# Source-type histogram of a four-layer graph kernel: one-hots eight edge columns wide, spread over two gather loops

## The chip, the cores and the metric

The kernel runs on one core of one Trainium2 chip. The metric is the device time of one execution in microseconds (us). The engines are TensorE (PE; its weight loads are PEld), VectorE (DVE), ScalarE (ACT), GpSimd (POOL), and SyncE (SP), which only starts transfers.

## The reference

Four graph layers follow one another over 3,125 nodes with 64 channels and 100,000 edges that are sorted by destination; after each comes a layer norm.

```python
x = _layernorm(x + L0(x, src, dst))                     # attention: exp(k[src].q[dst]), sums of v[src] by dst
x = _layernorm(x + L1(x, edge_attr_4, edge_index))      # sum, sum of squares, min and max by dst; then a GRU
x = _layernorm(x + L2(x, edge_index))                   # two rounds of h + segment_sum(h[src], dst), with MLPs
x = _layernorm(x + L3(edge_index, edge_type_9, x))
# in L3 only the last of three layers counts:
T = einsum('ne,reo->rno', x, weights[2])
m = concat([T[type, src] + bias[type], T[type + 9, dst] + bias[type + 9]])
hidden = segment_mean(m, concat([src, dst]))
```

A message of L3 depends on its node and its type alone. So the kernel needs, for each node, how many edges of each of the 9 types have it as source, and how many have it as destination. The counts by source are the **source-type histogram**: 3,125 nodes x 9 types, a count over all 100,000 edges.

## The kernel before, in words

Nodes are sorted by degree into 25 blocks of 128 (block b, lane p). The **first gather loop** (LOOP0, layer L0) and the **second** (LOOP1, layer L1) walk over the same 62 steps, in 31 pairs of one step for each of two buffers (u = 0, 1). A step holds up to 16 edge slots for each of 128 nodes of one block. For each slot that the step uses, POOL issues one indirect DMA (`gather`, L536), which fetches a row for each of the 128 nodes: 815 of them in each loop. The first loop also gathers the next step's edge records in the middle of each step (63 times).

Three things order the loops, all written by hand with semaphores:

- POOL may fill a buffer when VectorE has freed it: `L.free` starts at 2 and rises once in a step, at the end of VectorE's step in the first loop (L1543), and right after the sum of the gathered rows with the own row in the second (L1663, L1666). In the second loop POOL waits as well for a list of row indices (`lin`), which SP loads once VectorE has read the buffer (`index_used`, raised by L1663).
- VectorE starts a step when its rows have landed: L1508 in the first loop, L1663 in the second.
- All engines work their own instructions off in order.

A step of the first loop on VectorE: product with the query (L1508), score (L1511), small operations on 128x16 tiles (L1514 to L1525), twelve one-hots for the adjacency counts (L1531, `onehot`, in three groups of four, each of which waits for PE), then the weights (L1536), the sum of the step before (L1549, out of the PSUM tile `hist`, which the two buffers' sums `wsum` use), and the weighted values (L1539). PE sums the one-hots (L729) and the weighted values (L763).

A step of the second loop on VectorE: L1663 and L1667 (both operands in SBUF), L1670 (one operand is the PSUM tile `mm`), in the first 50 steps the histogram, in each even one of these also the unpacking of a tile of adjacency counts (L1681 to L1683), and then the sums, maxima and minima of the step before (L1646 to L1657).

The **histogram** is a product of one-hots. The edges stand as 125 rows of 800 columns; the source is split into its lane (`part`, 0 to 124) and a code of block and type (`code`, 0 to 224). For each column, VectorE makes `oh_lo` (125x128: lane equals `part`) and `oh_hi` (125x225: code equals `code`), each with one tensor_scalar (L1675, L1676) of an int16 ramp against one column. PE then adds the product to `hist` (L802). All 800 columns are done in the first 50 steps (HI = 25 pairs) of the second loop, 16 columns to a step in four groups of four, which use two buffers in turn. Before the first loop, `part` and `code` are worked out once (L1402 to L1410). After the second loop the histogram is copied out (L1700) and written to `cnt_tab`.

## Time and profile before

| what | us |
|---|---|
| three timed runs | 2984.52, 2991.82, 2991.82 (median 2991.82) |
| the profiled execution's own time | 2980.06 |
| its span, first to last instruction | 2978.4 |
| VectorE busy | 1818.3 (61%) |
| POOL busy | 1754.1 (59%) |
| PE matmul busy | 1715.2 (58%) |
| ACT busy | 1342.0 (45%) |
| 815 gathers of the first loop, busy | 797.3 |
| 815 gathers of the second loop, busy | 786.4 |
| 800 `oh_hi` and 800 `oh_lo`, busy (they overlap one another) | 232.8 and 217.9 |

Busy time is from an instruction's start to its end; on VectorE consecutive ones overlap a little. Idle time before a group is split by what ended it; "issue" is idle time in which the engine waited for nothing that the profile shows. Timelines give start and duration in us, counted from the span's start.

### The profile page before, as it was taken

To read this page: it belongs to the slowest core of one execution; us is meant where nothing else is said; L and a number is where in the kernel's file an instruction comes from. 1 tells how busy PE (TensorE), PEld (TensorE's weight loads), DVE (VectorE), ACT (ScalarE), POOL (GpSimd) and SP (SyncE) were. 2 spreads that over 40 slices of the span, in tenths; PEclk is the share of its full clock that TensorE was granted. 3 is DMA by queue.
4 is the path that set the end of the run, shared out by engine and by line. 5 is a ranking of instruction groups with operands and counts; after the bars stand their busy time and mean duration, and the time that the engine had idled before them with its cause. 6 is when DMAs were issued, how large, how long until landed. Compare 5 with 4: busy or idle time off the path is not lost.

```text
span 2978.4 us, 40179 instructions
## 1 busy us (share of the span) xinstructions
PE 1715.2 (58%) x8513; PEld 1128.9 (38%) x8514; DVE 1818.3 (61%) x4706; ACT 1342.0 (45%) x3804; POOL 1754.1 (59%) x1818
## 2 busy tenths in 40 slices
PE   2125555556545555564566766765566465488975
PEld 2112332333223223342344544543444345474542
DVE  6835555666444555556778888887777455512176
ACT  0013333444433434430677887886677672020132
POOL 3457777777777777721777777677777760000213
PEclk9997777787767677875676777776666777598955
DMA  5132222222222222210222222222221110164200
GB/s 138 52 77 59 58 58 62 59 63 62 59 63 61 59 62 62 62 33 21 59 58 59 70 59 62 59 66 59 58 59 45 31 27 2 76 255 143 79 1 11
DMA packets 124325, 186.41 MB, mean 63 GB/s; under 512 B 62045, under 2 KB 79154, under 8 KB 124127
## 3 DMA queue, kind: packets, MB, share of 16 engines
q0 software_dynamic: 57776, 89.59, 13.2%
q1 hardware_dynamic: 48894, 70.70, 7.3%
q10 hardware_dynamic: 17618, 25.71, 2.4%
q8 instruction: 13, 0.21, 0.0%
q14 instruction: 24, 0.20, 0.0%
HBM read 146.04 MB, written 39.84 MB: 62 GB/s over the span
## 4 chain that ended last, share of the span: by engine, by line
POOL 17%; PE 16%; issue 13%; DVE 9%; DVEq 3%; POOLq 2%; DMA 2%; ACT 1%; ACTq 0%
POOL arena L536 17%; PE mm L675 4%; PE l L871 3%; PE l L808 2%; PE l L897 1%; DVE oh_hi L1676 1%; DVE oh_lo L1675 1%; PE mm L871 1%; PE tp L659 1%; PE hist L871 1%; DMA arena<-kv_tab,rec 1%; PE mm L897 1%; POOLq L622 1%; POOLq L616 1%; PE mm L796 1%
## 5 line engine op out<-in xcount | busy, mean ns | idle before, releaser
L536 POOL DMA_INDIRECT arena<-b_tab,lin x815 | 786.4, 965 | 368.0 <-issue 247.0
L536 POOL DMA_INDIRECT arena<-kv_tab,rec x815 | 797.3, 978 | 250.6 <-issue 241.0
L729 PE MATMUL l<-arena,identB 128*128 128x512 bf16 x996 | 370.3, 534 | 464.4 <-DVE arena L1531 462.3
L1047 ACT ACTIVATE arena<-arena,lin 128x64 f32<-128x64 f32 x1984 | 479.5, 333 | 0.0
L808 PE MATMUL l<-arena,ident 128*128 128x137 f32 x1984 | 337.6, 345 | 65.8 <-ACT arena L1044 65.8
L729 PEld LDWEIGHTS l<-arena,identB 128*128 128x128 bf16 x996 | 111.1, 124 | 685.7 <-DVE arena L1531 555.3
L808 PEld LDWEIGHTS l<-arena,ident 128*128 128x128 f32 x1984 | 334.3, 254 | 77.6 <-ACT arena L1044 75.8
L802 PE MATMUL hist<-oh_hi,oh_lo 125*128 125x225 bf16 x800 | 186.9, 389 | 287.1 <-DVE oh_hi L1676 287.1
L1531 DVE TENSOR_SCALAR arena<-arena,digit 128x512 bf16<-128x512 int16 x744 | 257.5, 415 | 56.8 <-PE l L729 42.8
L1508 DVE TENSOR_TENSOR arena<-arena 128x1024 f32<-128x1024 f32 x62 | 76.0, 1225 | 331.9 <-DMA arena<-kv_tab,rec 331.9
L763 PEld LDWEIGHTS hist<-arena,ident 128*128 128x128 f32 x1984 | 231.8, 196 | 46.6 <-DVE arena L1539 46.6
L763 PE MATMUL hist<-arena,ident 128*128 128x68 f32 x1984 | 238.3, 279 | 13.4 <-DVE arena L1539 13.0
L536 POOL DMA_INDIRECT arena<-cnt_tab,infoR x25 | 26.7, 1067 | 364.5 <-DVEq L1823 357.2
L802 PEld LDWEIGHTS hist<-oh_hi,oh_lo 125*128 125x128 bf16 x800 | 86.3, 130 | 408.5 <-DVE oh_hi L1676 393.1
L1676 DVE TENSOR_SCALAR oh_hi<-codeI,hist_code 125x225 bf16<-125x225 int16 x800 | 232.8, 297 | 0.0
L1675 DVE TENSOR_SCALAR oh_lo<-laneI,hist_part 125x128 bf16<-125x128 int16 x800 | 217.9, 275 | 0.0
L989 ACT ACT_TABLE_LOAD x31 | 39.8, 1283 | 365.3 <-DVEq L1526 365.3
L1663 DVE TENSOR_TENSOR arena<-arena 128x1024 f32<-128x1024 f32 x62 | 76.2, 1229 | 190.8 <-DMA arena<-b_tab,lin 177.8
L998 ACT ACTIVATE arena<-T,digit,negdigit 128x512 bf16<-128x512 f32 x248 | 188.3, 806 | 8.6
L995 ACT ACTIVATE T<-arena,negcode 128x512 f32<-128x512 int16 x248 | 164.5, 710 | 4.3
L796 PE MATMUL mm<-Wslots,eaT 48*128 48x512 f32 x248 | 124.6, 623 | 48.8 <-ACT eaT L1036 43.3
L1044 ACT ACTIVATE arena<-arena 128x1024 f32<-128x1024 f32 x62 | 66.4, 1071 | 174.3 <-DVE arena L1670 174.3
(382 smaller groups left out, 2694.8 us busy)
## 6 DMA issues: line engine op xcount, KB each, us to landing
arena<-at_tab SPq DMA_DIRECT2D x50, 800.0 KB, 5.7
at_tab<-T ACTq DMA_DIRECT2D x25, 800.0 KB, 3.4
arena<-kv_tab,rec POOLq DMA_INDIRECT x815
arena<-b_tab,lin POOLq DMA_INDIRECT x815
at_pack<-arena SPq DMA_DIRECT2D x25, 256.0 KB, 2.1
T<-at_pack SPq DMA_DIRECT2D x25, 256.0 KB
lin_tab<-lin ACTq DMA_DIRECT2D x62, 64.0 KB, 1.6
lin<-lin_tab SPq DMA_DIRECT2D x62, 56.0 KB
```

The source lines that it names most:

```text
L536: return pool.indirect_dma_start(dst, None, table, offs(ap=index, axis=0))
L729: last = pe.matmul(l3[:, 0, :], identB[:], hot[:, j], start=False, stop=True, skip_group_check=True)
L763: last = pe.matmul(wsum[u], ident[:], weighted[u][:, s], start=(s == 0), stop=(s == SLOTS - 1))
L796: last = pe.matmul(mm[:, j, :], eaT[u], Wslots[:, 8 * j:8 * j + 8].rearrange("p s c -> p (s c)"), start=True, stop=True)
L802: last = pe.matmul(hist[:, 0:NB * R], oh_lo[:, q % 2, j], oh_hi[:, q % 2, j], start=False, stop=True, skip_group_check=True)
L808: last = pe.matmul(l3[:, u, 0:2 * C + R], ident[:], hh[u][:, s], start=(s == 0), stop=(s == SLOTS - 1))
L995: act.activation(distance[k], colI, ACT.Abs, bias=negcode[u][:, j + k:j + k + 1])
L998: last = act.activation(onehotA[:, j + k], distance[k], ACT.Relu, scale=negdigit[u][:, j + k:j + k + 1], bias=digit[u][:, SLOTS - 4 + j + ...
L1047: last = act.activation(dst[:, s], hh[u][:, s, 0:C], ACT.Identity, bias=bias[:, s:s + 1])
L1531: last = ts(onehot[:, (u + q) % 2, j], colI, G[u][:, s, 2 * C:2 * C + 1], digit[u][:, s:s + 1], op0=ALU.is_equal, op1=ALU.mult)
L1675: ts(oh_lo[:, q % 2, j], laneI[0:ROW], part[:, t], None, op0=ALU.is_equal)
L1676: last = ts(oh_hi[:, q % 2, j], codeI[0:ROW], code[:, t], None, op0=ALU.is_equal)
```

## The change

`oh_lo` and `oh_hi` are now made eight columns at a time, by one tensor_tensor each. The columns are the innermost dimension: the output is 125 x 128 x 8 or 125 x 225 x 8 in bf16. The first operand is the ramp with every value repeated eight times, also in bf16 (`lane_of`, `code_of`, made by a copy once before each loop, since the place that they lie in is used by others in between). The second is eight columns of `part` or `code`, now bf16 too (`partB`, `codeB`), read again for each of the 128 or 225 values. PE takes its operands out of these tiles with a step of eight elements. The 800 columns are spread over the first 50 steps of both loops, eight to a step. In the first loop they stand behind the twelve one-hots and ahead of the wait for the exponentials. `wsum` moves from the `hist` tile to two banks of `l3`, since `hist` now adds up during the first loop. The loops of PE and VectorE over the first gather are each split into one over 25 pairs with the histogram and one over the rest without.

```diff
-        oh_lo = sb("oh_lo", [ROW, 2, 4, P], BF16)
-        oh_hi = sb("oh_hi", [ROW, 2, 4, NB * R], BF16)
+        oh_lo = sb("oh_lo", [ROW, 2, P, 8], BF16)
+        hots = lambda v: v[0:ROW].bitcast(BF16).rearrange("p (c j) -> p c j", j=8)
+        oh_hi = [[hots(T1[:, 1024 + 900 * u:1924 + 900 * u]) for u in range(2)],
+                 [hots(arena[:, o:o + 900]) for o in (1120, 25400)]]
+        lane_of = [hots(arena[:, o:o + 512]) for o in (22860, 12768)]
+        code_of = [hots(arena[:, o:o + 900]) for o in (20474, 3140)]
...
-        wsum = [hist[:, 0:C + HEADS], hist[:, 256:256 + C + HEADS]]
+        wsum = [l3[:, 1, 0:C + HEADS], l3[:, 2, 0:C + HEADS]]
...
+            def count_types(n, g, u):
+                pe.wait_ge(hist_oh, g + 2)
+                for j in range(8):
+                    last = pe.matmul(hist[:, 0:NB * R], oh_lo[:, u, :, j], oh_hi[n][u][:, :, j],
+                                     start=False, stop=True, skip_group_check=True)
+                last.then_inc(hist_mm, 1)
...
                     with pe.If(new > 0):
                         transpose_counts(finished(word))
+                    if with_hist:
+                        count_types(0, 2 * i + u, u)
...
-                for q in range(4 if with_hist else 0):
-                    pe.wait_ge(hist_oh, 8 * i + 4 * u + q + 2)
-                    for j in range(4):
-                        last = pe.matmul(hist[:, 0:NB * R], oh_lo[:, q % 2, j], oh_hi[:, q % 2, j],
-                                         start=False, stop=True, skip_group_check=True)
-                    last.then_inc(hist_mm, 1)
+                if with_hist:
+                    count_types(1, 2 * i + u + 2 * HI, u)
...
-            stt(out=code, in0=code, scalar=float(R), in1=htyp, op0=ALU.mult, op1=ALU.add)
+            stt(out=codeB, in0=code, scalar=float(R), in1=htyp, op0=ALU.mult, op1=ALU.add)
+            dve.tensor_copy(partB, part)
+            d()
+            dve.tensor_copy(lane_of[0], bc(laneI[0:ROW], 8))
+            dve.tensor_copy(code_of[0], bc(codeI[0:ROW], 8))
             d().then_inc(hist_oh, 1)
...
+            def type_hots(n, g, t, u):
+                dve.wait_ge(hist_mm, g + 1)
+                cols = bass.ds(t, 8)
+                tt(oh_lo[:, u], lane_of[n], bm(partB[:, cols], P), ALU.is_equal)
+                tt(oh_hi[n][u], code_of[n], bm(codeB[:, cols], NB * R), ALU.is_equal).then_inc(hist_oh, 1)
...
                     last.then_inc(oh_ready, 1)
+                if with_hist:
+                    type_hots(0, 2 * i + u, 8 * (2 * i + u), u)
                 dve.wait_ge(exp_ready, 2 * i + u + 1)
...
             dve.memset(accS, 0.0)
+            dve.tensor_copy(lane_of[1], bc(laneI[0:ROW], 8))
+            dve.tensor_copy(code_of[1], bc(codeI[0:ROW], 8))
             begin_loop(LOOP1, windows=False)
...
-                for q in range(4 if with_hist else 0):
-                    dve.wait_ge(hist_mm, 8 * i + 4 * u + q + 1)
-                    for j in range(4):
-                        t = bass.ds(16 * (2 * i + u) + 4 * q + j, 1)
-                        ts(oh_lo[:, q % 2, j], laneI[0:ROW], part[:, t], None, op0=ALU.is_equal)
-                        last = ts(oh_hi[:, q % 2, j], codeI[0:ROW], code[:, t], None, op0=ALU.is_equal)
-                    last.then_inc(hist_oh, 1)
+                if with_hist:
+                    type_hots(1, 2 * i + u + 2 * HI, 8 * (2 * i + u) + 16 * HI, u)
```

## Rows read from the trace of the kernel before

**Rows 1.** The page, busy share of the span in 40 slices.

```profile
DVE  6835555666444555556778888887777455512176
POOL 3457777777777777721777777677777760000213
```

**Rows 2.** Groups of instructions on POOL (busy us, mean ns; idle before, releasers).

```profile
L536 POOL DMA_INDIRECT arena<-kv_tab,rec x815 | 797.3, 978 | 250.6 <-issue 241.0 <-DMA rec<-rec_tab,win 7.0 <-DVEq L1465 2.5
L536 POOL DMA_INDIRECT arena<-b_tab,lin x815 | 786.4, 965 | 368.0 <-issue 247.0 <-DVEq L1465 108.5 <-DMA lin<-lin_tab 12.5
```

**Rows 3.** Waits of POOL, window 1850:2016 (us in total, times, longest).

```profile
POOL arena L536 <- DMA lin<-lin_tab: 11.6, 4, 5.0
```

**Rows 4.** Waits of VectorE for rows: the first loop, then its window 515:760.

```profile
DVE arena L1508 <- DMA arena<-kv_tab,rec: 331.9, 62, 17.0
...
DVE arena L1508 <- DMA arena<-kv_tab,rec: 47.9, 16, 4.0
```

**Rows 5.** Windows of L536 alone: stretch, length, POOL busy (count), PEclk, DMA share, GB/s.

```profile
1420.00:1850.00 430.00, 326.87 (x338) 0.70 0.23 62
1850.00:2016.00 166.00, 118.49 (x122) 0.72 0.23 62
2016.00:2275.00 259.00, 196.34 (x205) 0.68 0.21 57
2285.00:2450.00 165.00, 123.56 (x130) 0.71 0.15 30
```

**Rows 6.** Timeline of POOL and VectorE, end of a step of the first loop.

```profile
218.79 0.95 POOL L536 DMA_INDIRECT rec<-rec_tab,win  x1 [0.30 <-issue]
218.84 0.22 DVE L1536 TENSOR_TENSOR arena<-expd,mask 128x64 f32<-128x64 f32 x1
219.26 1.23 DVE L1539 TENSOR_TENSOR arena<-arena 128x1024 f32<-128x1024 f32 x1
220.04 1.27 POOL L536 DMA_INDIRECT arena<-kv_tab,rec  x1 [0.30 <-issue]
```

**Rows 7.** Timeline of POOL and VectorE, second loop, three places.

```profile
1507.54 1.23 DVE L1663 TENSOR_TENSOR arena<-arena 128x1024 f32<-128x1024 f32 x1 [1.59 <-DMA arena<-b_tab,lin]
1507.59 1.99 POOL L536 DMA_INDIRECT arena<-b_tab,lin  x1 [0.31 <-issue]
...
2300.57 1.22 DVE L1670 TENSOR_TENSOR arena<-arena,mm 128x1024 f32<-128x1024 f32 x1 [0.15 <-issue]
2301.54 0.94 POOL L536 DMA_INDIRECT arena<-b_tab,lin  x1 [0.30 <-issue]
```

**Rows 8.** Timeline, a step of the second loop: a gather and the first one-hot.

```profile
1424.66 0.94 POOL L536 DMA_INDIRECT arena<-b_tab,lin  x1 [0.30 <-issue]
1424.83 0.25 DVE L1675 TENSOR_SCALAR oh_lo<-laneI,hist_part 125x128 bf16<-125x128 int16 x1
```

**Rows 9.** Groups of instructions on VectorE; the last is the one cast before the loops.

```profile
L1676 DVE TENSOR_SCALAR oh_hi<-codeI,hist_code 125x225 bf16<-125x225 int16 x800 | 232.8, 297 | 0.0
L1675 DVE TENSOR_SCALAR oh_lo<-laneI,hist_part 125x128 bf16<-125x128 int16 x800 | 217.9, 275 | 0.0
L1539 DVE TENSOR_TENSOR arena<-arena 128x1024 f32<-128x1024 f32 x62 | 76.0, 1226 | 4.6
...
147.57 0.58 DVE L1406 CAST hist_part<-arena 125x800 f32<-125x800 int32 x1
```

**Rows 10.** Timeline, ahead of the first loop (first row) and the second loop's first gather.

```profile
156.80 0.18 DVE L1416 CAST small<-infoR 128x25 f32<-128x25 int32 x1 [5.20 <-DMA infoR<-own_tab]
...
1402.15 0.94 POOL L536 DMA_INDIRECT arena<-b_tab,lin  x1 [108.50 <-DVEq L1465]
```

**Rows 11.** Timeline of the shortest stretch of the first loop, then the histogram's four matmuls.

```profile
711.23 1.23 DVE L1508 TENSOR_TENSOR arena<-arena 128x1024 f32<-128x1024 f32 x1 [0.91 <-DMA arena<-kv_tab,rec]
716.63 4.86 PE L729 MATMUL l<-arena,identB 128*128 128x512 bf16 x12 [4.43 <-DVE arena L1531]
...
1892.06 0.94 PE L802 MATMUL hist<-oh_hi,oh_lo 125*128 125x225 bf16 x4 [2.93 <-DVE oh_hi L1676]
```

More of the change, by code:

```diff
@@ L190, in build @@
         negrel = sb("negrel", [P, R])
-        oh_lo = sb("oh_lo", [ROW, 2, 4, P], BF16)
-        oh_hi = sb("oh_hi", [ROW, 2, 4, NB * R], BF16)
-        part = sb("hist_part", [ROW, NROW])[:]
-        code = sb("hist_code", [ROW, NROW])[:]
+        oh_lo = sb("oh_lo", [ROW, 2, P, 8], BF16)
[4 more added lines that the diff above has]
+        code_of = [hots(arena[:, o:o + 900]) for o in (20474, 3140)]
+        part = at(24000, ROW, NROW)
+        code = at(24800, ROW, NROW)
+        partB = sb("hist_part", [ROW, NROW], BF16)[:]
+        codeB = sb("hist_code", [ROW, NROW], BF16)[:]
         htyp = at(22650, ROW, NROW, dt=I32)
@@ L743, in _ @@
             pe.wait_ge(oh_ready, 1)
+            pe.wait_ge(hist_oh, 1)
+            pe.matmul(hist[:, 0:NB * R], zerosb[:, 0:P], zerosb[:, 0:NB * R], start=True, stop=True)
             clear_counts()
+            def count_types(n, g, u):
[4 more added lines that the diff above has]
+                last.then_inc(hist_mm, 1)
             pe.matmul(wsum[1], zerosb[:, 0:P], zerosb[:, 0:C + HEADS], start=True, stop=True)
@@ L748, in _, with step0 @@
             pairs = pe.value_load(totI[0:1, 0:1], min_val=HI + 1, max_val=STEPS // 2 - 8)
-            with pe.Fori(0, pairs) as i:
-                for u in range(2):
+            def step0(i, u, with_hist):
+                if True:
                     word = pe.value_load(stepW[0:1, bass.ds(2 * i + u, 1)], min_val=0, max_val=WMAX)
@@ L766, in _ @@
                         transpose_counts(finished(word))
+                    if with_hist:
+                        count_types(0, 2 * i + u, u)
+            with pe.Fori(0, HI) as i:
+                for u in range(2):
+                    step0(i, u, True)
+            with pe.Fori(HI, pairs) as i:
+                for u in range(2):
+                    step0(i, u, False)
             pe.wait_ge(ohA_ready, 2 * pairs + 1)
@@ L812, in _ @@
             pe.wait_ge(w_diag, 1)
-            pe.wait_ge(hist_oh, 1)
-            pe.matmul(hist[:, 0:NB * R], zerosb[:, 0:P], zerosb[:, 0:NB * R], start=True, stop=True)
             pe.matmul(l3[:, 1, 0:2 * C + R], zerosb[:, 0:P], zerosb[:, 0:2 * C + R], start=True, stop=True).then_inc(
@@ L1499, in _ @@
             dve.wait_ge(col_ready, 1)
+            d().then_inc(hist_mm, 2)
             d().then_inc(oh_summed, 2)
@@ L1502, in _, with step0 @@
             d().then_inc(oh_ready, 1)
-            def step0(i, u):
+            def type_hots(n, g, t, u):
[3 more added lines that the diff above has]
+                tt(oh_hi[n][u], code_of[n], bm(codeB[:, cols], NB * R), ALU.is_equal).then_inc(hist_oh, 1)
+            def step0(i, u, with_hist):
                 blk = step_head(LOOP0, i, u)
@@ L1551, in _ @@
             pairs = dve.value_load(totI[0:1, 0:1], min_val=HI + 1, max_val=STEPS // 2 - 8)
-            with dve.Fori(0, pairs) as i:
+            with dve.Fori(0, HI) as i:
                 for u in range(2):
-                    step0(i, u)
+                    step0(i, u, True)
+            with dve.Fori(HI, pairs) as i:
+                for u in range(2):
+                    step0(i, u, False)
             dve.wait_ge(LOOP0.rec_landed[0], 16 * (pairs + 1))
@@ L1698, in _ @@
             d().then_inc(edges_counted, 1)
-            dve.wait_ge(hist_mm, 8 * HI + 2)
+            dve.wait_ge(hist_mm, 4 * HI + 2)
             dve.tensor_copy(histo[:], hist[:, 0:NB * R]).then_inc(hist_done, 1)
```

1 line of the change is left out of this document (removed).

## The prediction

> **What bounds the kernel now.** I read the slices first. Through both gather loops POOL stands at 7 tenths while VectorE goes from 4 or 5 in the first to 8 in the second [rows 1]. Seven tenths is POOL's ceiling: a gather takes 0.95 to 0.98 us and the next starts 0.30 us later, for no cause that the profile shows (241.0 us before the 815 gathers of the first loop, 247.0 in the second) [rows 2]. So 1.25 us per gather is the pace of both loops (797.3 + 250.6 = 1048 us for the first's 815, 786.4 + 368.0 - 108.5 = 1046 for the second's), and only what delays a gather counts.
>
> Two things delay one. First a **wait**. The first loop has none that matters. The second has 12.5 us for the index list, which SP loads only once VectorE has read the buffer [rows 2]; 11.6 of it, in 4 waits of up to 5.0 us, falls in 1850 to 2016, where VectorE is the slower engine [rows 3]. In the first loop VectorE waits for its rows instead: 331.9 us over 62 steps, 5.4 a step, and 47.9 over 16 steps, 3.0 a step, in the fastest stretch, 515 to 760 [rows 4].
>
> Second a **hold**, which is easy to miss because it is booked as busy time. An undisturbed gather takes 0.94 us. One that starts while VectorE runs a tensor_tensor with both operands in SBUF takes longer: L1539 runs from 219.26 to 220.49, the gather of 220.04 takes 1.27, so it was held for 0.33, that is until 0.12 us before L1539's end [rows 6]. The gather of 1507.59, 0.05 us into L1663 (to 1508.77), takes 1.99: held for 1.05, again to 0.12 before the end. Beside L1670, of the same size but with one operand in PSUM, a gather takes 0.94 [rows 7]. The rule that I take: a gather starting within such an operation waits until 0.12 us before its end, one already running isn't touched.
>
> The Trainium skill speaks against this change too: its page SBUF — State Buffer, section "Who interferes with whom", has a VectorE instruction with two SBUF inputs contend with a GpSimd instruction that reads SBUF. The trace agrees on what is held; the page also lets the first to start shut out the other for the whole instruction, and there L1539, started 0.47 us into a gather and still 1.23 long, disagrees.
>
> **The change part by part.** The sum is against the profiled execution, 2980.06 us.
>
> *Price of the new operations.* No two-operand instruction on 2-byte data stands in the trace. Upper bound: L1539, 1024 elements in 1.226 us, about 0.16 + 1.04 ns an element. Lower: the one-hots of today, with one tensor operand of 2 bytes, where 97 more elements (L1676 against L1675) cost 22 ns, 0.23 an element. Between lies the cast L1406, 800 elements in 0.58: 0.52 ns [rows 9]. It moves as many bytes per element on its read side as two 2-byte operands do, so I take it: `oh_lo` (1024) 0.69 us, `oh_hi` (1800) 1.10, together 1.7 with their overlap of 0.08.
>
> In a sentence of its own: the Trainium skill's page VectorE: DVE Perf Modes, section "Mode 2×_1P — pack two bf16 into one 32-bit read", lets a tensor_tensor on 16-bit tensors of step 1 do two elements a cycle, and no run here shows one yet.
>
> *VectorE's load.* Second loop: 16 pairs of small operations were booked with 9.0 us a step (450.7 over 50 steps; they overlap) [rows 9]; 1.7 us takes their place. First loop: 1.7 more on a mean slack of 5.4, and 3.0 in the fast stretch. The shortest slack, 0.91 [rows 11], turns into a lateness of some 0.4 us, since the hold below lengthens POOL's step too; POOL is a whole buffer ahead, so I cost it at nothing (0 to 2 us). Behind the new pair wait L1536, L1549 and L1539, and behind these the buffer's release; its cover is the same slack.
>
> *Waits for the index list* in the second loop go: 11.6 - 4 x 0.305 = **-10.4 us**.
>
> *Old holds in the second loop.* With VectorE late, L1663 and L1667 start at any phase of a gather; when it waits for rows, they start right behind a gather's start and hold little. Mean gather: 0.967, 0.971 and 0.958 us in the three stretches with histogram, 0.950 in the one without [rows 5]. Brought to 0.950: 338 x 0.0167 + 122 x 0.0208 + 205 x 0.0073 = **-9.7 us** (bounds 0 and -14).
>
> *New holds, first loop.* The last of the twelve one-hots ends so that L1536 starts 0.05 us behind a gather's start (218.84 against 218.79) [rows 6]. `oh_lo` would stand there: 0.05 to 0.74, with `oh_hi` from 0.66 to 1.76. The next gather, at 1.25, falls into `oh_hi` and is held until 1.64: 0.39. L1539 then starts at 2.10, the next gather at 2.89, again 0.79 into it, so its old hold of 0.32 stays. 50 x 0.39 = **+19.5 us**.
>
> *New holds, second loop.* The first one-hot starts 0.17 behind a gather (1424.83 against 1424.66) [rows 8]. `oh_lo` 0.17 to 0.86, `oh_hi` 0.78 to 1.88, the gather at 1.25 is held until 1.76: 0.51. 50 x 0.51 = **+25.5 us**.
>
> For the range: at 0.23 ns both are over by 0.94 and 1.06, ahead of the gather at 1.25, and hold nothing. At 0.45 ns `oh_hi` ends at 1.56 and 1.68, the holds are 0.19 and 0.31, together +25. At 1.04 ns `oh_lo` takes 1.23 and `oh_hi` 2.03: in the first loop `oh_hi` starts 0.05 ahead of the gather at 1.25 and holds it as in rows 7, 1.86 us; should the gather slip in before it, the following one is held 0.61; in the second loop 0.70.
>
> *Set-up.* The copies of the ramps before the first loop (1.8 us) and of `part` (0.6) lie in VectorE's wait of 5.20 us for `infoR` [rows 10]: nothing, at most 1 us if they hold one of the scatters that fill it. Before the second loop POOL stands idle until VectorE's start of the loop (108.50, released by L1465) [rows 10], so there the two copies count in full: 0.69 + 1.10 = **+1.8 us** (3.3 at 1.04 ns).
>
> *PE.* Four of the histogram's matmuls take 0.94 us [rows 11], eight 1.9. In the first loop they follow the weighted sums and end before the next step's one-hots: PE still idles 4.43 us before those in the shortest stretch [rows 11]. Even at double the time, for the step of eight elements, 3.8 fits: nothing (0 to 3 us). Clearing `hist` and the move of `wsum` cost nothing: PE and the one VectorE read of 68 columns are not waited for.
>
> Sum: -10.4 - 9.7 + 19.5 + 25.5 + 1.8 = **+26.7 us**, so 3006.8 against 2980.06. The median of the runs, 2991.82, lies 11.8 above the profiled execution. I carry the difference over to it: **3018.5 us**, slower by 0.9%. A measurement of this kernel can tell about 0.3%, 9 us, from no change.
>
> **Rivals.**
>
> *A. The wide operations don't hold the gathers* (at 0.23 ns an element they end too early; or 2-byte operands, or the repeated row, take no hold): then only the relief of the second loop is left: -10.4 - 9.7 + 1.8 = -18.3, 2973.5 us, faster. Its place is the gather that starts inside `oh_hi`; it decides in its favour below a mean hold of 0.09 us per step. For it: the slack of VectorE [rows 4] and that the trace has no such operation. Against: every long SBUF pair that a gather fell into held it, within 0.01 us of the same rule [rows 6, 7]. Chance 0.17.
>
> *B. The operations run at one element per 1.04 ns* and the change doesn't get the rate it is laid out for. Holds of 0.61 to 1.86 and 0.70 a step: 30 to 93 and 35 us, with set-up 3.3 and the gains, +49 to +111: 3041 to 3103 us. For it: every tensor_tensor in the trace runs so [rows 9]. Against: the cast's 0.52. Chance 0.13.
>
> *C. About no change*: the holds come to 10 to 27 us and are paid back by the gains (0.45 ns gives +25 and with it +6.7 in all): -9 to +9, 2983 to 3001 us. Chance 0.12.
>
> **How the numbers follow.** The forecast has 0.58, with a range of its own of 3001 to 3038 (holds 0.15 us a step off either way, old holds 0 to -14, small terms 3). Faster by over 0.3% is A, 0.17; within 0.3% is C, 0.12; slower is the forecast and B, 0.71. A range from 2970 to 3050 takes in A, C and the forecast, and leaves out most of B.
>
> **What would show it.** Right: the gathers' mean rises to about 1.00 us in the first loop (0.978 + 19.5/815) and 0.98 to 0.99 in the second, with one gather a step at 1.3 to 1.5 us beside `oh_hi`; the new groups have means near 0.69 and 1.10 us; the wait for `lin` is gone; POOL's 0.30 between gathers stays. Wrong: gathers beside `oh_hi` at 0.94 us (A), means of 1.2 and 2.0 us (B), VectorE's wait for rows in the first loop near zero with POOL waiting on L1543, which I left out, or PE's wait ahead of L729 gone.

## The result and the profile after

The changed kernel takes **3039.64 us** (median of 9 runs, 3029.87 to 3050.95) against 2985.70 us for the kernel before in 10 runs on the same chip: **1.0184 times** as long, 95% interval 1.0165 to 1.0202. The forecast was 3018.5 and slower by 0.9%; it is slower by 1.8%. The sign was right, and so was the main cause, gathers held by the new pair; the change was twice as large as forecast. The profiled execution is at the top of its runs: 3050.59 us, span 3048.9.

The slices, as [rows 1]:

```profile
DVE  6836656666645555556556566664555555513176
POOL 3457777777677777750677777777777770000213
PEclk9985666666655557785577777776667677598965
```

VectorE is at 5 or 6 tenths in both loops, POOL still at 7: the load was evened out, and the ceiling stayed where it was. Then the groups, POOL's as [rows 2] and the new ones where [rows 9] stood; busy us, mean ns, idle before, releasers:

```profile
L542 POOL DMA_INDIRECT arena<-b_tab,lin x815 | 806.4, 989 | 359.3 <-issue 247.5 <-DVEq L1487 110.3 <-DMA lin<-lin_tab 1.5
L542 POOL DMA_INDIRECT arena<-kv_tab,rec x815 | 825.3, 1013 | 268.0 <-issue 248.1 <-DVEq L1574 12.2 <-DMA rec<-rec_tab,win 5.2
...
L542 POOL DMA_INDIRECT rec<-rec_tab,win x63 | 66.4, 1053 | 34.7 <-issue 18.9 <-DVEq L1494 15.8
...
L757 PE MATMUL hist<-arena,oh_lo 125*128 125x225 bf16 x400 | 170.5, 583 | 250.6 <-DVE arena L1531 250.6
```

The second loop's gathers got 806.4 - 786.4 = 20.0 us longer; the wait for `lin` fell from 12.5 to 1.5, that for the loop's start grew from 108.5 to 110.3. The first loop's gathers got 28.0 longer (the 63 of `rec`, 59.6 before, another 6.8), and their idle time rose by 17.4, of which 12.2 waits for VectorE to free the buffer (L1574), a releaser that [rows 2] doesn't have; the rest is booked under "issue", up to 4.8 us at once.

The two new instructions (duration ns min/median/max):

```profile
L1530 DVE TENSOR_TENSOR oh_lo<-arena,hist_part x100: 671/683/687, 200.6 to 2330.0; 125x1024 bf16<-125x1024 bf16 x100
...
L1531 DVE TENSOR_TENSOR arena<-arena,hist_code x50: 1087/1090/1096, 1480.2 to 2330.6; 125x1800 bf16<-125x1800 bf16 x50
```

0.683 and 1.09 us (1.083 in the first loop), forecast 0.69 and 1.10. And a hold of the kind forecast, in a quiet step of the second loop (timeline of VectorE and POOL):

```profile
1515.68 0.94 POOL L542 DMA_INDIRECT arena<-b_tab,lin  x1 [0.31 <-issue]
1515.85 0.68 DVE L1530 TENSOR_TENSOR oh_lo<-arena,hist_part 125x1024 bf16<-125x1024 bf16 x1
1516.45 1.09 DVE L1531 TENSOR_TENSOR arena<-arena,hist_code 125x1800 bf16<-125x1800 bf16 x1
1516.93 1.42 POOL L542 DMA_INDIRECT arena<-b_tab,lin  x1 [0.30 <-issue]
```

`oh_lo` starts 0.17 behind a gather, the next gather takes 1.42 instead of 0.94: held by 0.48, where 0.51 was forecast.

**Where the 70.5 us between the two profiled spans lie.** From the first gather's start to the last one's end the first loop takes 1178.5 us instead of 1126.4 (+52.1, `rec` included), the second 1055.4 instead of 1045.9 (+9.5). Ahead of the first loop it is +0.9, between them +1.8, behind them +6.2 (536.5 against 530.3; it is 530 to 538 in all kernels below, so this is scatter). For each gather I took what it lasts above 0.944 us as its hold, put it to the VectorE instruction that was running 0.06 us after its start (of two that overlap, the later), and took idle time above 0.305 us as wait:

| us | before | after | difference |
|---|---|---|---|
| first loop, holds by `oh_lo`, `oh_hi` | - | 7.6, 22.9 | +30.5 |
| first loop, weighted values (L1539, now L1570) | 19.2 | 14.8 | -4.4 |
| first loop, adjacency one-hots (L1531, now L1560) | 4.4 | 10.2 | +5.8 |
| first loop, others, above all L1508 (now L1537) | 4.5 | 7.3 | +2.8 |
| first loop, waits | 2.0 | 19.4 | +17.4 |
| second loop, holds by `oh_lo`, `oh_hi` | - | 1.0, 22.9 | +23.9 |
| second loop, other holds | 17.1 | 13.1 | -4.0 |
| second loop, waits | 11.2 | 0.8 | -10.4 |

The second loop went as forecast but for one term, the old holds. The first lost 52 where 19.5 were forecast. Its gathers met the pair in three ways. In 22 of the 50 steps one started 0.6 us into `oh_hi`, as forecast, and was held 0.36. In 10 it started 0.27 into `oh_hi` and was held 0.82, to the end of `oh_hi`, where the forecast's rule (to 0.12 ahead of the end) gives 0.69. In 14 it started within `oh_lo` (11) or within the last one-hot ahead of it (3), and was held until `oh_hi` ended, 1.1 to 1.8 us. The longest:

```profile
741.10 2.75 POOL L542 DMA_INDIRECT arena<-kv_tab,rec  x1 [0.30 <-issue]
```

It starts 0.22 us into the last one-hot; `oh_lo` follows at 741.21, and `oh_hi` ends at 742.90. The three gathers of this kind stand in the table under L1560, with 5.4 of its 10.2 us, but most of that is the pair's. The waits are the other new thing in the first loop. VectorE's and PE's waits in the first loop (us in total, times, longest), to be set beside [rows 4]:

```profile
DVE arena L1537 <- DMA arena<-kv_tab,rec: 252.5, 52, 16.8
DVE arena L1560 <- PE l L735: 93.1, 62, 6.1
...
PE l L735 <- DVE arena L1560: 139.2, 56, 20.5
PE l L779 <- DVE arena L1570: 99.9, 58, 2.1
```

The kernel before, same view:

```profile
DVE arena L1531 <- PE l L729: 42.8, 62, 0.7
...
PE l L729 <- DVE arena L1531: 462.3, 65, 21.3
```

VectorE's slack fell by 79.4 us (331.9 to 252.5), 1.6 a step, close to the 1.7 costed. Part of that is luck: VectorE also waits 50.3 us more for PE (93.1 against 42.8), and a loop that is 52.1 us longer gives about as much back. But PE's slack ahead of the one-hot counts fell from 462.3 to 139.2, and VectorE now waits up to 6.1 us for PE. One of the worst steps, in the lines that matter:

```profile
706.62 1.23 DVE L1570 TENSOR_TENSOR arena<-arena 128x1024 f32<-128x1024 f32 x1
707.89 5.57 PE L779 MATMUL l<-arena,ident 128*128 128x68 f32 x32 [2.14 <-DVE arena L1570]
...
713.25 3.40 PE L757 MATMUL hist<-T,oh_lo 125*128 125x225 bf16 x8
...
722.97 1.38 DVE L1560 TENSOR_SCALAR arena<-arena,digit 128x512 bf16<-128x512 int16 x4 [5.61 <-PE l L735]
724.26 0.68 DVE L1530 TENSOR_TENSOR oh_lo<-arena,hist_part 125x1024 bf16<-125x1024 bf16 x1
724.50 2.40 POOL L542 DMA_INDIRECT arena<-kv_tab,rec  x1 [0.30 <-issue]
...
728.38 0.94 POOL L542 DMA_INDIRECT arena<-kv_tab,rec  x1 [1.47 <-DVEq L1574]
```

PE idles 2.14 us for the weighted values, which VectorE now makes after the pair; PE then needs 5.57 us for the weighted sums and 3.4 for the histogram, so the next step's counts are late, VectorE stands 5.61 us, and the buffer comes free late. Besides, a gather that started within `oh_lo` took 2.40 us: it was held through `oh_hi` too. Before the change such a group took 3.79 us, in the step just ahead of [rows 11], which is two steps further on in the loop:

```profile
707.54 3.79 PE L763 MATMUL hist<-arena,ident 128*128 128x68 f32 x32
```

Over the 50 steps the idle time ahead of this group has a median of 2.14 us (1.28 to 2.14) where it was 0.09 (0 to 0.53), and the group itself one of 5.87 us (3.79 to 7.10) where it was 3.79 (3.72 to 4.13).

**The theories.** (1) Holds by the wide pair cost some 54 us in both loops (some 60 with the three gathers above). (2) PE's path through a step of the first loop grew too long, and this makes the waits: by the matmuls' step of eight elements (2a), or by the idle time that the pair puts ahead of the weighted sums, after which they run slowly (2b). Rival: VectorE's added load alone makes the waits, whatever PE does.

### The profile page after: what moved, and what is told of

Read it like the earlier page. It is cut to its first block, busy times and chain, and to the rows that moved or that the text cites. A ratio compares the mean times of both kernels' runs of the same rounds, so it can differ in the third digit from the quotient of the medians.

```text
span 3048.9 us, 37112 instructions
## 1 busy us (share of the span) xinstructions
PE 2024.0 (66%) x8513; PEld 1304.0 (43%) x8514; DVE 1698.1 (56%) x3311; ACT 1344.0 (44%) x3804; POOL 1809.0 (59%) x1818
## 3 DMA queue, kind: packets, MB, share of 16 engines
q0 software_dynamic: 57776, 89.59, 13.1%
## 4 chain that ended last, share of the span: by engine, by line
POOL 19%; PE 15%; issue 12%; DVE 6%; ACT 4%; POOLq 2%; DMA 2%; DVEq 1%; ACTq 0%; SPq 0%
POOL arena L542 19%; PE mm L681 4%; PE l L889 3%; ACT arena L1065 2%; PE l L915 1%; PE l L829 1%; PE tp L665 1%; PE hist L889 1%; PE mm L889 1%; DMA arena<-kv_tab,rec 1%; POOLq L628 1%; PE mm L915 1%; PE mm L821 1%; POOLq L622 1%; PE hist L757 1%
## 5 line engine op out<-in xcount | busy, mean ns | idle before, releaser
L542 POOL DMA_INDIRECT arena<-b_tab,lin x815 | 806.4, 989 | 359.3 <-issue 247.5
L542 POOL DMA_INDIRECT arena<-kv_tab,rec x815 | 825.3, 1013 | 268.0 <-issue 248.1
L735 PE MATMUL l<-arena,identB 128*128 128x512 bf16 x996 | 381.3, 547 | 141.4 <-DVE arena L1560 139.2
L829 PE MATMUL l<-arena,ident 128*128 128x137 f32 x1984 | 364.6, 364 | 69.1 <-ACT arena L1062 69.1
L779 PE MATMUL l<-arena,ident 128*128 128x68 f32 x1984 | 343.7, 355 | 99.9 <-DVE arena L1570 99.9
L829 PEld LDWEIGHTS l<-arena,ident 128*128 128x128 f32 x1984 | 367.4, 273 | 96.2 <-ACT arena L1062 79.1
L779 PEld LDWEIGHTS l<-arena,ident 128*128 128x128 f32 x1984 | 332.8, 266 | 133.9 <-DVE arena L1570 133.9
L757 PE MATMUL hist<-arena,oh_lo 125*128 125x225 bf16 x400 | 170.5, 583 | 250.6 <-DVE arena L1531 250.6
L1560 DVE TENSOR_SCALAR arena<-arena,digit 128x512 bf16<-128x512 int16 x744 | 257.1, 415 | 107.4 <-PE l L735 93.1
L1698 DVE TENSOR_TENSOR arena<-arena 128x1024 f32<-128x1024 f32 x62 | 76.6, 1235 | 371.2 <-DMA arena<-b_tab,lin 368.6
L1537 DVE TENSOR_TENSOR arena<-arena 128x1024 f32<-128x1024 f32 x62 | 76.0, 1226 | 253.3 <-DMA arena<-kv_tab,rec 252.5
L757 PEld LDWEIGHTS hist<-arena,oh_lo 125*128 125x128 bf16 x400 | 53.8, 148 | 371.9 <-DVE arena L1531 296.6
L757 PE MATMUL hist<-T,oh_lo 125*128 125x225 bf16 x400 | 170.0, 582 | 0.0
L889 PE MATMUL l<-arena 128*128 128x192 bf16 (+1 forms) x750 | 97.8, 294 | 57.5 <-DVEq L1829 38.8
```

Of the source, the lines that this page charges most:

```text
L542: return pool.indirect_dma_start(dst, None, table, offs(ap=index, axis=0))
L735: last = pe.matmul(l3[:, 0, :], identB[:], hot[:, j], start=False, stop=True, skip_group_check=True)
L757: last = pe.matmul(hist[:, 0:NB * R], oh_lo[:, u, :, j], oh_hi[n][u][:, :, j], start=False, stop=True, skip_group_check=True)
L779: last = pe.matmul(wsum[u], ident[:], weighted[u][:, s], start=(s == 0), stop=(s == SLOTS - 1))
L829: last = pe.matmul(l3[:, u, 0:2 * C + R], ident[:], hh[u][:, s], start=(s == 0), stop=(s == SLOTS - 1))
L889: last = pe.matmul(conv_banks[k][:, 0:w], atL[k][:, cols(t)], parts[:, t].rearrange("p k c -> p (k c)"), start=(t == 0), stop=(t == NB - 1))
```

## The experiments

The diffs are shortened and are against the changed kernel. The experiments ran on three chips, on which the kernel before had medians of 2986.87 (1 to 4), 2984.35 (5 to 7 and 9) and 2987.41 us (8 and 10); the ratios are to these.

**1. `pe_dense`: the matmuls read 128 and 225 adjacent elements, the one-hots are made as before.** The products then pair other elements, so the source counts aren't the reference's; nothing else changes.

```diff
-  pe.matmul(hist, oh_lo[:, u, :, j], oh_hi[n][u][:, :, j], ...)
+  pe.matmul(hist, flat(oh_lo[:, u])[:, 128*j:128*(j+1)], flat(oh_hi[n][u])[:, 225*j:225*(j+1)], ...)
```

> The changed kernel, but TensorE takes each of its eight pairs of operands as a run of neighbouring elements out of the same tiles instead of with a step of eight; the counts of types are not those of the reference. Theory (the step of eight makes TensorE slow, and TensorE bounds the first loop's short steps): the eight matmuls of a step fall from 3.4 to 4 us to about 1.9, their mean from 0.58 to about 0.40, the granted clock of the first loop comes back from 0.60-0.65 to above 0.70, POOL's 17 us of waits in the first loop go, and the time is 3015 to 3025 us against 3039.6. Rival (the matmuls are slow because the granted clock is low, whatever the step): means stay near 0.58 and the time stays within 6 us of 3040. The holds of gathers stay in both.

3022.9 us, ratio 1.012 (1.0103 to 1.0137).

```profile
L757 PE MATMUL hist<-arena,oh_lo 125*128 125x225 bf16 x400 | 84.4, 392 | 275.3 <-DVE arena L1532 275.3
...
L542 POOL DMA_INDIRECT arena<-kv_tab,rec x815 | 810.5, 994 | 250.6 <-issue 238.6 <-DMA rec<-rec_tab,win 9.4 <-DVEq L1488 2.5
```

With the step of eight a matmul lasts 583 ns instead of 392. Matmuls overlap one another, so what a step pays is read from the group's busy time: 170.5 / 50 = 3.4 us against 84.4 / 50 = 1.7, twice the time. Without it POOL's idle time in the first loop is back at 250.6, to the tenth what it was before: VectorE's load is the same as in the changed kernel, so the rival falls. The weighted sums stay slow (median 0.421 us a matmul), so this alone makes no wait. The holds stay, as does the second loop (1056.4 us).

**2. `psum_operand`: the wide pair reads its eight values from PSUM instead of SBUF.** These aren't the edges' values, so the source counts aren't the reference's; the matmul that clears `hist` is widened to cover them. The pair's durations stay (0.68 and 1.08 us).

```diff
-  tt(oh_lo[:, u], lane_of[n], bm(partB[:, cols], P), ALU.is_equal)
+  tt(oh_lo[:, u], lane_of[n], bm(hist[0:ROW, 256:260].bitcast(BF16), P), ALU.is_equal)   # oh_hi alike
```

> The changed kernel, but the eight repeated values that both wide comparisons read come out of eight unused 2-byte places in PSUM instead of SBUF; the one-hots, and so the counts of types, are not those of the reference. Theory (a gather is held by an operation with both operands in SBUF): the two operations still take 0.68 and 1.08 us, gathers beside them take 0.94, the mean gather falls from 1.013 to about 0.98 in the first loop and from 0.989 to about 0.95 in the second, 45 to 50 us in all; TensorE's part stays, so the time is about 2992 us. Rival (the gathers are slowed by VectorE's writing, or by the load on memory, not by the second operand): the means and 3040 stay. A third way: PSUM makes the operations slower (1.2 and 2.0 us), then VectorE gets late in the first loop and the time is 3000 to 3020.

3021.86 us, ratio 1.0122 (1.01 to 1.0144).

```profile
L542 POOL DMA_INDIRECT arena<-kv_tab,rec x815 | 811.2, 995 | 276.8 <-issue 253.1 <-DVEq L1575 15.4 <-DMA rec<-rec_tab,win 5.8
...
L542 POOL DMA_INDIRECT arena<-b_tab,lin x815 | 785.5, 964 | 360.4 <-issue 247.3 <-DVEq L1487 109.6 <-DMA lin<-lin_tab 3.5
```

In the second loop the holds fall from 37.0 to 16.1 us and the loop from 1055.4 to 1036.3: the forecast's mechanism, shown with little but the operand's home changed. (The Trainium skill says that a VectorE instruction "with at most one SBUF input", outside the modes that use two ports for one tensor, does not contend with GpSimd: SBUF — State Buffer, section "Who interferes with whom". The runs agree for this pair: 0.6 us of holds by it are left in the second loop.) In the first loop the pair's holds go as well, but the weighted values' hold is 25.8 instead of 14.8, since gathers that are no longer delayed meet L1571 at a worse phase, and the waits are 28.2: the loop gets only 12 us shorter, where the pair's holds were 30.5. That PE's path makes these waits too is shown by experiment 6, where they fall to 3.0. The time is 30 us above the 2992 that I expected.

**3. `narrow_split`: the change's split over both loops alone**, eight columns a step, with sixteen of the narrow instructions of before, and with `part`, `code` and the adjacent one-hots as they were.

```diff
-  tt(oh_lo[:, u], ...); tt(oh_hi[n][u], ...)
+  for q in range(2):
+      for j in range(4):
+          ts(oh_lo[:, q, j], laneI, part[:, c], None, op0=ALU.is_equal)
+          ts(oh_hi[:, q, j], codeI, code[:, c], None, op0=ALU.is_equal)
```

> The kernel before, with its narrow one-hots and neighbouring operands for TensorE, but spread over both loops, eight columns to a step, in two groups of four. It computes the whole reference. Theory (spreading is good, wide two-operand comparisons and stepped operands are what cost): no hold beside the histogram, TensorE's eight matmuls in 1.9 us, the second loop's 11 us of waits and 10 us of old holds gone, so 2965 to 2972 us against 2985.7. Rival (VectorE's 2.9 us more per step of the first loop, on a slack of 3.0 in its fast stretch, makes the buffers late): the first loop gains waits of 10 to 25 us, and the time is 2978 to 2995.

3034.24 us, ratio 1.0146 (1.0128 to 1.0164), far above both of the times that I had expected. The split with narrow operations costs nearly as much as the whole change, in part by other ways. The first loop takes 1172.1 us. PE's matmuls are dense here (0.391), yet idle ahead of the weighted sums it is longer, 3.43 us, and they need 7.09:

```profile
432.81 1.23 DVE L1564 TENSOR_TENSOR arena<-arena 128x1024 f32<-128x1024 f32 x1
432.92 1.93 POOL L536 DMA_INDIRECT arena<-kv_tab,rec  x1 [0.30 <-issue]
434.09 7.09 PE L774 MATMUL l<-arena,ident 128*128 128x68 f32 x32 [3.43 <-DVE arena L1564]
```

Waits are 25.7; VectorE's load is larger here too, and no run parts its share from PE's. L1564 alone holds 33.3 us: the sixteen move it to a phase at which a gather starts 0.11 behind it. In the second loop the narrow ones hold gathers as well, 14.4 us in all, which the forecast's rule of two SBUF operands had left out:

```profile
2149.65 1.58 POOL L536 DMA_INDIRECT arena<-b_tab,lin  x1 [0.30 <-issue]
2149.68 0.27 DVE L1524 TENSOR_SCALAR oh_hi<-codeI,hist_code 125x225 bf16<-125x225 int16 x1
2149.87 0.24 DVE L1523 TENSOR_SCALAR oh_lo<-laneI,hist_part 125x128 bf16<-125x128 int16 x1
2150.03 0.27 DVE L1524 TENSOR_SCALAR oh_hi<-codeI,hist_code 125x225 bf16<-125x225 int16 x1
```

Each lasts a quarter of a microsecond, but they overlap, and the gather gets in only when the row ends: held 0.64, to 2150.29.

**4. `wide_second`: the wide instructions alone**, all of the histogram in the second loop, two pairs a step.

```diff
-  type_hots(0, 2 * i + u, 8 * (2 * i + u), u)       # first loop: none
-  type_hots(1, 2 * i + u + 2 * HI, 8 * (2 * i + u) + 16 * HI, u)
+  for q in range(2):
+      type_hots(1, 4 * i + 2 * u + q, 16 * (2 * i + u) + 8 * q, q)
```

> The wide comparisons all in the second loop, sixteen columns to a step as two pairs of operations, the first loop without any, wsum still in l3. It computes the whole reference. Theory: the first loop goes back to the time of before (gathers 0.978, no waits, clock above 0.70), the second keeps the relief of 20 us and pays two holds a step, 0.5 to 1.0 us: 25 to 50 us. About 2995 to 3015 us. Rival (moving wsum out of the hist bank is part of the first loop's loss): the first loop stays longer than before by more than 5 us.

3037.52 us, ratio 1.0163 (1.0146 to 1.018). The first loop is back at 1129.2 us (before 1126.4) although `wsum` is in its new bank: that move costs nothing, as forecast. The second takes 1091.7: 38.2 of holds by the pairs, and 24.0 of waits for `lin`, as VectorE waits 108.1 us for PE:

```profile
L542 POOL DMA_INDIRECT arena<-b_tab,lin x815 | 819.7, 1006 | 386.1 <-issue 248.0 <-DVEq L1486 114.1 <-DMA lin<-lin_tab 24.0
```

Its wait, 1400 to 2330:

```profile
DVE arena L1702 <- PE mm L819: 108.1, 33, 4.8
```

The matmuls for 16 columns take PE 6.6 us a step, so PE is the late one, and VectorE's shorter work gives `lin` nothing. This is what my 2995 to 3015 us left out; I had expected the holds alone.

**5. `half_width`: four of each eight columns.** Half the columns aren't counted; PE still issues eight matmuls, the four columns twice.

```diff
-  cols = bass.ds(t, 8);  tt(oh_lo[:, u], lane_of[n], ...)
+  cols = bass.ds(t, 4);  tt(oh_lo[:, u, :, 0:4], lane_of[n][:, :, 0:4], ...)   # oh_hi alike
```

> The changed kernel, but each pair of wide comparisons makes only the first four of its eight columns, and TensorE multiplies these four twice; half of the columns are left out of the count. Theory (a gather is held only if it starts inside one of the two operations, and both start right behind a gather's start): the pair lasts about 0.95 us and is over before the next gather starts, so the holds beside it go altogether, 54 us in the two loops together (30 in the first, 24 in the second), not half of them; with VectorE 0.8 us a step shorter the waits of the first loop shrink a little. 2975 to 2990 us. Rival (the holds go with the time that two-operand operations run): 27 us go, about 3010 us.

2967.5 us against 2984.35 us, ratio 0.995 (0.9932 to 0.9968), a little faster than before and below the 2975 to 2990 that I expected.

```profile
419.25 0.95 POOL L542 DMA_INDIRECT rec<-rec_tab,win  x1 [0.30 <-issue]
419.30 0.41 DVE L1530 TENSOR_TENSOR oh_lo<-arena,hist_part 125x512 bf16<-125x512 bf16 x1
419.64 0.61 DVE L1531 TENSOR_TENSOR T<-arena,hist_code 125x900 bf16<-125x900 bf16 x1
420.50 0.94 POOL L542 DMA_INDIRECT arena<-kv_tab,rec  x1 [0.30 <-issue]
420.60 1.22 DVE L1570 TENSOR_TENSOR arena<-arena 128x1024 f32<-128x1024 f32 x1
...
421.87 3.79 PE L779 MATMUL l<-arena,ident 128*128 128x68 f32 x32 [0.94 <-DVE arena L1570]
```

The pair runs from 0.05 to 1.00 behind a gather's start, so the gather at 1.25 finds nothing to be held by; L1570, which starts 0.10 into that gather, is over 0.07 behind the next one's start. The first loop has 14.6 us of holds, fewer than the 28.1 of before, though it does more. PE idles 0.94 us here (0.15 to 1.40 over the steps, median 1.05), and the weighted sums stay at 3.79.

**6. `dense_psum`: edits 1 and 2 together** (source counts not the reference's).

> The changed kernel with both: TensorE reads neighbouring elements, and the repeated values of both comparisons lie in PSUM; the counts of types are not those of the reference. Theory (stepped operands and two operands in SBUF are the two costs, and they are separate): the second loop takes 1036 us as with the PSUM operand alone, the first has no waits of POOL and some 10 us of holds more than before, by L1570 and L1538 at a less kind phase: 2990 to 3000 us, against 3022 with either one alone. Rival (VectorE's 1.7 us more per step of the first loop is a cost of its own): the waits of 26 us that the PSUM kernel has in the first loop stay by more than half, above 3005 us.

2994.47 us against 2984.35 us, ratio 1.0025 (1.001 to 1.004). Of the changed kernel's excess of 1.8% about 0.25% is left (0.1 to 0.4), most of it in the weighted values' hold (36.4 us in the first loop, 19.2 before). Waits are 3.0 and 2.0. The pair's second SBUF operand and PE's step of eight together account for the slowdown.

**7. `one_matmul`: one of the eight matmuls a step**, seven of eight columns not counted.

```diff
-  for j in range(8):
+  for j in range(1):
```

> The changed kernel with one of the eight histogram matmuls of each step; seven of eight columns are left out of the count. Theory (TensorE's time in a step bounds the first loop's short steps, by the matmuls' step of eight and by the lower granted clock that comes with it): no waits of POOL in the first loop, granted clock there above 0.74, the weighted sums' matmuls back from 0.42 to 0.28 us, time as with dense operands or a little less, 3012 to 3022 us. Rival (the first loop's clock falls for another reason, such as the sums' move to another bank): clock below 0.70 and weighted matmuls near 0.36 us as in the kernel with dense operands.

3019.8 us, ratio 1.0104 (1.0074 to 1.0134). POOL's first-loop idle time is 250.6, but the weighted sums' matmuls are as slow as with all eight, where I had expected 0.28 us and a clock above 0.74; over 180 to 1400 us it is 0.65. The rows of these matmuls between 200 and 1100 us (duration ns min/median/max), in this kernel, the changed kernel, the kernel before, `half_width` and `pair_behind` (experiment 8):

```profile
L779 PE MATMUL l<-arena,ident x1536: 275/421/482, 204.8 to 1086.5; 128*128 128x68 f32 x192
```
```profile
L779 PE MATMUL l<-arena,ident x1504: 274/421/483, 203.9 to 1099.2; 128*128 128x68 f32 x188
```
```profile
L763 PE MATMUL hist<-arena,ident x1585: 258/275/422, 201.5 to 1100.0; 128*128 128x68 f32 x199
```
```profile
L779 PE MATMUL l<-arena,ident x1600: 274/275/426, 203.1 to 1090.5; 128*128 128x68 f32 x178
```
```profile
L779 PE MATMUL l<-arena,ident x1531: 247/275/421, 203.0 to 1099.9; 128*128 128x68 f32 x192
```

So neither the histogram's matmuls nor their load make them slow, and 2b stands beside 2a. The move of the sums to another bank, the rival that I had named, doesn't either: `wide_second` has it too, and a group there takes 3.79 us.

**8. `pair_behind`: the wide pair behind the weighted values** instead of ahead of them.

```diff
+  # behind L1570 and the buffer's release
+  if with_hist:
+      type_hots(0, 2 * i + u, 8 * (2 * i + u), u)
```

> The changed kernel, but in the first loop the pair of wide comparisons stands behind the weighted values and the release of the buffer instead of ahead of them; the whole reference is computed. Theory (the pair ahead of the weighted values leaves TensorE idle for 2.1 us before the weighted sums, and these then run at the lower granted clock): the idle time before them goes back below 1 us, their matmuls from 0.42 to 0.28 us, a step's 32 from 5.2-7.1 to 3.8 us, the first loop's clock from 0.66 to above 0.70; its 19 us of waits shrink below 5, its holds stay within 10 us of 63: 3015 to 3027 us. Rival (the clock falls because the loop holds more work for TensorE): matmuls stay at 0.42 and the clock below 0.68.

3032.57 us against 2987.41 us, ratio 1.0154 (1.0139 to 1.0169): outside what I expected. The median matmul is 275 ns again (row above), the granted clock over 180 to 1400 us is 0.73 where the changed kernel has 0.66 and the kernel before 0.75, and VectorE waits 42.8 us for PE, as before. So the slow sums come from where the pair stands (2b), and the waits are gone, although PE still has its step of eight. The waits thus need 2a (they go in `pe_dense` and `one_matmul`) and probably 2b as well; but here the buffer is also released before the pair, which alone helps POOL, and no run parts the two. But the pair costs more at its new place (timeline of a step):

```profile
434.39 0.69 DVE L1530 TENSOR_TENSOR oh_lo<-arena,hist_part 125x1024 bf16<-125x1024 bf16 x1 [0.26 <-issue]
435.00 1.09 DVE L1531 TENSOR_TENSOR T<-arena,hist_code 125x1800 bf16<-125x1800 bf16 x1
435.26 1.65 POOL L542 DMA_INDIRECT arena<-kv_tab,rec  x1 [0.30 <-DMA rec<-rec_tab,win]
```

A gather starts 0.26 into `oh_hi` and is held 0.71; it is so in all 50 steps, 35.1 us.

**9. `two_places`: four columns in each of two places of a step**, the whole histogram: one set where the change has it, the other in the first loop at the head of the step and in the second behind the sums of the step before. The pairs are as short as in `half_width`, and PE's step is four elements.

```diff
+  type_hots(0, g, 8 * g, u, 0)        # head of the step
   ...
-  type_hots(0, g, 8 * g, u)           # before the weighted values
+  type_hots(0, g, 8 * g, u, 1)
```

> A version that computes the whole reference: pairs of four columns, one pair where the change has it and one in a time in which VectorE is idle (first loop: ahead of the wait for rows; second loop: behind the sums of the step before), so that each pair, 0.95 us, can lie between two starts of gathers; TensorE reads with a step of four. Theory: the pair at the old place holds nothing; the second holds something at a phase that isn't set by a gather, 0.1 to 0.3 us, 10 to 30 us in all; TensorE's step of four costs less than that of eight. 2985 to 3015 us. Rival (holds depend on total time, not on phase): about as the change, 3030 to 3040 us.

3012.04 us, ratio 1.0083 (1.0062 to 1.0104). The first loop takes 1121.3 us, 5 less than before the change. The second takes 1074.9 with 34.2 us of waits for `lin`. PE's waits in it, 1450 to 2100:

```profile
PE hist L759 <- DVE arena L1534: 280.7, 75, 6.0
```

With the second set ahead of the sums PE stands waiting for VectorE, and VectorE for the sums; experiment 10 tests this.

**10. `two_places_late`: the same, but in the second loop PE takes the second set behind its sums.**

```diff
-  count_types(1, 2 * i + u + 2 * HI, u)
+  count_types(1, 2 * i + u + 2 * HI, u, (0,))
   ...                                  # the sums of the step
+  count_types(1, 2 * i + u + 2 * HI, u, (1,))
```

> As two_places, but in the second loop TensorE takes the second four columns behind the sums, not ahead of them, so that it doesn't wait there for the end of VectorE's step; the whole reference is computed. Theory (the second loop's 32 us of waits in two_places came from that wait alone): the second loop falls from 1075 to about 1043 us, the first stays at 1118 and below the 1123 of the kernel before: 2972 to 2984 us, a little faster than before. Rival (VectorE's second pair itself delays the second loop): it stays above 1060 us and the time above 2995.

**2984.23 us** (12 runs, 2980.02 to 2994.72) against 2987.41 us (17 runs), ratio 0.9988 (0.9979 to 0.9996): level with the kernel before, and the best version here of the new layout that computes the whole reference. I had expected 2972 to 2984 us, with a second loop of about 1043; it takes 1050.3.

```profile
L543 POOL DMA_INDIRECT arena<-b_tab,lin x815 | 801.3, 983 | 361.6 <-issue 248.1 <-DVEq L1492 112.6 <-DMA lin<-lin_tab 0.9
L543 POOL DMA_INDIRECT arena<-kv_tab,rec x815 | 793.7, 974 | 250.6 <-issue 235.6 <-DMA rec<-rec_tab,win 12.5 <-DVEq L1492 2.5
```

Idle time is at its floor in both loops, and the first loop's gathers are 3.6 us shorter than before. The second loop's 31.9 us of holds, 16.5 by the short pairs, take back what `lin` gave.

All kernels together; length of each loop, holds and waits as in the table above:

| kernel | us | first loop: length, holds, waits | second loop: length, holds, waits |
|---|---|---|---|
| before | 2985.70 | 1126.4, 28.1, 2.0 | 1045.9, 17.1, 11.2 |
| after | 3039.64 | 1178.5, 62.8, 19.4 | 1055.4, 37.0, 0.8 |
| `pe_dense` | 3022.90 | 1154.1, 55.8, 2.0 | 1056.4, 37.9, 0.8 |
| `psum_operand` | 3021.86 | 1166.5, 42.1, 28.2 | 1036.3, 16.1, 2.5 |
| `dense_psum` | 2994.47 | 1143.7, 44.4, 3.0 | 1039.9, 20.4, 2.0 |
| `one_matmul` | 3019.80 | 1146.7, 48.3, 2.0 | 1056.1, 37.8, 0.6 |
| `narrow_split` | 3034.24 | 1172.1, 50.1, 25.7 | 1053.4, 33.2, 2.6 |
| `wide_second` | 3037.52 | 1129.2, 30.9, 2.0 | 1091.7, 50.4, 23.7 |
| `half_width` | 2967.50 | 1112.9, 14.6, 2.0 | 1035.6, 15.9, 2.0 |
| `pair_behind` | 3032.57 | 1164.2, 65.9, 2.0 | 1053.2, 34.7, 0.8 |
| `two_places` | 3012.04 | 1121.3, 22.9, 2.0 | 1074.9, 25.3, 32.0 |
| `two_places_late` | 2984.23 | 1123.5, 25.2, 2.0 | 1050.3, 31.9, 0.7 |

## Why the prediction was right, and where its sizes were off

- **The pace and the price of the pair: right.** POOL's 0.30 between gathers stayed, and 0.683 and 1.09 us were forecast as 0.69 and 1.10. The cast was the right neighbour in time; that the bytes read are the reason, no run tests.
- **The index list: right**, -10.4 in both. The trace of after doesn't say whether the split or the wide operations did it; `narrow_split` (0.9 us of `lin` waits) and `wide_second` (24.0) say the split.
- **New holds, second loop: right**, 22.9 by `oh_hi` against 25.5, and 1.0 by `oh_lo`. `psum_operand` shows their cause.
- **New holds, first loop: mis-sized.** "50 x 0.39 = +19.5": it came to 30.5, and some 5 more stand under the last one-hot. The phase was read from one step, with `oh_lo` 0.05 behind a gather; 22 of the 50 steps have it. In the others it drifts, and a gather that meets `oh_lo`, or the one-hot just ahead, is held over both.
- **"Old holds in the second loop, -9.7": failed.** L1663 and L1667 held 12.7 us before and hold 13.1 after (as L1698 and L1702). Only what the narrow one-hots and the unpacking held went, some 4 us. That VectorE waits for its rows gives it no kind phase. The longest hold shows it: L1698 waited 3.71 us for its rows and then started 0.08 ahead of a gather.

```profile
1861.00 1.23 DVE L1698 TENSOR_TENSOR arena<-arena 128x1024 f32<-128x1024 f32 x1 [3.71 <-DMA arena<-b_tab,lin]
1861.08 1.96 POOL L542 DMA_INDIRECT arena<-b_tab,lin  x1 [0.30 <-issue]
```

- **"PE: nothing (0 to 3 us)": the step that failed most.** I laid eight matmuls at double time, 3.8 us, into a slack of 4.43, and they took 3.4. What I didn't cost is that the pair stands between the last adjacency one-hot and the weighted values, so that PE idles there, mostly 2.14 us, and then needs 5.87 us (median) for 3.79 us of work. 2.1 + 3.4 + 2.1 = 7.6 us, well over 4.43; and in each of the 50 steps the three together are over it. The consequence was among the signs of being wrong (VectorE's wait for rows small, POOL waiting for the release, PE's wait ahead of L729 gone), and it came in part: 17.4 us of waits.
- **VectorE's lateness, 0 to 2: right for VectorE alone.** In `pe_dense` it has the same load and POOL waits 2.0, as before. What made POOL wait was PE.
- **Set-up: right**, +1.8 ahead of the second loop and +0.9 ahead of the first.
- **The sum**: forecast +26.7, between the profiled executions +70.5, between the medians +53.9. In the profiled pair the terms missed are 17.4 of waits, 11.0 of holds by the pair in the first loop, 4.2 of other holds there (the three under the last one-hot are in it), 5.7 of old holds that stayed, 6.2 behind the loops, 0.9 of set-up, less 1.6 of holds in the second loop: 43.8. The 16.6 us by which the profiled pair differs more than the medians are scatter between executions, which this table can't place.
- **What was luck.** The time lies within 1% of the forecast, but this says little: 6.1 us of the distance were closed by the starting median, 2991.82 of three runs where ten gave 2985.70. It lies inside 2970 to 3050, which takes in three of the four cases, and just outside the forecast's own 3001 to 3038.
- **Rivals.** A (no holds) is what `half_width` nearly did, 2967.5 against its 2973.5: it is true of four columns an operation, not of eight. B's time, 3041 to 3103, lay close to the result but its cause is excluded by the durations. C wanted 10 to 27 us of holds; there were 54.

## What to carry to other kernels

When gathers by GpSimd set the pace, an instruction of VectorE with two SBUF operands costs what is left of it when the next gather starts: a pair that ends between two starts (1.25 us apart here) costs little, as in `half_width`, and one of 1.7 us costs nearly each time. Short ones with one tensor operand aren't free either when they come in an unbroken row. Before an operation is put ahead of what PE waits for, add to PE's chain both the idle time and the slower clock behind it, and not only the added matmuls. A layout that suits VectorE (columns innermost) is PE's stride: price the matmul with it, by the busy time of a row of them and not by the duration of one.

## What I had not expected of the hardware

- **A step of eight bf16 elements doubles the time of a row of matmuls**: eight of 225 columns take 3.40 us against 1.71 with adjacent elements (`pe_dense`); one lasts 582 ns against 395, and 381 with a step of four (`two_places_late`), where they follow one another every 0.20 us instead of every 0.40. Both operands have the step in all runs, so these don't say which of the two costs. The Trainium skill's page SBUF — State Buffer, section "Door 1: The DMA port swizzle (why `[64,N]` ≈ `[32,N]`)", says that consecutive accesses to one 16-byte line run at full bandwidth and wants two in each line; a step of four gives two of them, a step of eight one, and the runs fit that. Its "8 bf16" as a free stride they do not bear out.
- **A late operand ahead of 32 matmuls made most of them 0.42 us each instead of 0.275**, granted clock 0.66 instead of 0.75 over 180 to 1400 us, a mix of the two levels 1.2 and 2.4 GHz. Between 180 and 1150 us of the changed kernel's trace 558 of these matmuls start while the granted clock is 2.4 GHz, with a median of 0.275 us, and 1010 while it is 1.2 GHz, with 0.421. PE idled 1.28 to 2.14 us ahead of them there; with 0.15 to 1.40 us (`half_width`) they stayed at 0.275. The idle time and the slower sums cost 2.1 + 2.1 = 4.2 us of a step, more than the 3.4 of the matmuls that the change adds.
- **A gather can be held over two or three instructions in a row**: 2.40 us at 724.50 and 2.75 at 741.10. Of twelve that started within `oh_lo` in the first loop one, at 356.84, got in ahead of `oh_hi`, held 0.28; the other eleven were held through both.
- **Narrow one-hots, with one tensor operand, hold gathers too** when they come in an unbroken row: 14.4 us in the second loop of `narrow_split`, 0.64 in the row shown. The Trainium skill's page SBUF — State Buffer, section "Who interferes with whom", names tensor_scalar among the operations that can take the ports shared with GpSimd, and these holds fit that.
